# Class scores and values from the transposed local output, residual rows copied, new orders on all engines

## The chip, the cores and the metric

One core of a Trainium2 chip runs the whole kernel, all in fp32 (the large products as three products of rounded parts). The metric is the device time of one execution in microseconds (us), the median over runs of the same program.

## What is computed

A small vision tower on 64 images. Patches are embedded by a convolution (256 channels, 6 x 6 patches of each image used); each 3 x 3 window is pooled by attention into one of 4 rows per image ("local output"), a class token attends to these 4, and the 6 tokens of each image go through attention and a top-2 mixture of 8 experts. The part that the change touches, in the reference's words:

```python
local_out = red + agg @ la_proj_w + la_proj_b
gq = (_ln(cls, ga_ln_q_g, ga_ln_q_b) @ ga_wq).reshape(b, H8, DH)
gkv = _ln(local_out, ga_ln_kv_g, ga_ln_kv_b) @ ga_wkv      # keys and values of the class attention
gattn = softmax(einsum('bhd,bhnd->bhn', gq * scale, gk))
gagg = einsum('bhn,bhnd->bhd', gattn, gv).reshape(b, 1, C)
cls_out = cls + gagg @ ga_proj_w + ga_proj_b
patch_out = local_out @ mod_w + mod_b
```

The rows patch_out, cls_out and cls_tok are normalised, go through the attention over 6 tokens, and are added to its projection as the residual.

## The kernel before

The program is written out by hand for five engines; each runs its own list in order, and semaphores say what it waits for. Rows lie on 128 partitions. There are 18 patch tiles (TILES) in 6 groups of three; 9 tiles make a window (wt 0 and 1). The 8 PSUM banks are used one after the other by a table, FILLS: `wait_full` waits until a named use of a bank is filled, `wait_copied` and `wait_free` until it, or the use before it, has been read out.

**To about 81 us.** TensorE takes a group of convolutions (`conv`, L435), turns the group (`turn_group`, L459) and computes keys and values (`keys_values`, L512). ScalarE rounds the patches (L918), copies convolution rows out (L896), turned rows (L937) and keys/values scaled by rstd (L957). VectorE computes the low parts (`patches_lo`, L1398 and L1400; `turned_lo`, L1421), moments (L1293), the window scores (L1345, L1347), softmax weights (`window_weights`, L1358 to L1362) and value products (L361). GpSimd sums windows and takes the root of each variance (L1183). The window mean is normalised on VectorE (L1307), turned (`window_query_turn`) and multiplied into the query (`window_query`, L492). `class_query` (L529) and `class_keys` (L539) fold the class query into a vector per head, u.

**The tail, 81 to 131.5 us.** `tail_agg` (L553) sums and turns the value products, `local_rows` (L578) and `local_columns` (L588) give the local output both ways round, `patch_rows` (L598) the rows of patch_out. The local output is also normalised into poolnorm, turned (`tail_pool`) and scaled by ScalarE into poolT (L992), from which TensorE computes the class scores (`global_scores`, L626) and values (`global_values`, L636). VectorE does the class softmax (L1565 to L1574) and weighs the values (L1577), `global_aggregate` (L647) sums them, `class_rows` (L657) gives cls_out. Each of the three row tiles is normalised (`in_normalise`), turned (`turn_in`) and multiplied into queries, keys and values (`tile_qkv`, L735). The attention goes in three blocks of tokens, (0, 1, 2), (3, 4) and (5): products (L382), dots (L1508), scores (L1514 to L1521) on VectorE, exponential on ScalarE (L1084), weights (`att_weights`, L1529 to L1534), then values (L373): tokens 1, 2, 0, 3 and a part of 5 on GpSimd, the rest on VectorE. Meanwhile `out_begin` computes the three residual sums once more in the banks (L595, L598, L654, L657, L673). `turn_context` (L751) and `out_proj` (L760) add the attention's result to them. `turn_mid` and `router` (L774) follow, with two spare matmuls, `keep_clock` (L781), ahead of the last router step.

**Experts, from 131.5 us.** Eight experts, gate and up products (L846) and down products (L859), with VectorE, ScalarE and GpSimd preparing weights beside them.

On ScalarE the order around the tail is, in the program's words:

```python
keys_values_copy(5)
for c in range(CC):
    aggregate_copy(0, c)
window_exp(1)
copy_pair(LOT_BANK[0], "loT0", loT[:, 0, :, :])
```

and on GpSimd the values wait for a block's weights:

```python
pool.wait_ge(att_step[0], ATT)
for t in (1, 2, 0):
    values(t)
```

## Time and profile before

| | |
|---|---|
| median of 3 runs | 232.03 us (231.34 to 233.36) |
| the profiled execution | 232.45 us |
| its span, first to last instruction | 230.7 us |
| busy: TensorE matmul / VectorE / ScalarE / GpSimd | 92% / 66% / 46% / 32% |
| mean granted TensorE clock | 0.975 |
| chain that ended last, by engine | PE 70%, DVE 11%, DMA 9%, ACT 4% |

PE is TensorE's matmuls, PEld its weight loads, DVE is VectorE, ACT ScalarE, POOL GpSimd. An fp32 matmul of the program stands as two passes in the trace, so x4 there is two matmuls. Times count from the start of the span. A group's line gives its first start and the time that it covers; what stands in square brackets is the idle time ahead of it and who ended it. Ends of matmuls are modelled and overlap the next one, so the pieces of the chain are the better measure of how fast TensorE gets on.

### The profile page before, as it was taken

The page shows a single profiled execution, that of the slowest core. Times are in us where ns is not written, and L with a number is a line of the kernel's source. Part 1 is how long each engine was busy: PE and PEld are TensorE (multiplying, and loading weights), DVE is VectorE, ACT ScalarE, POOL GpSimd, SP SyncE. Part 2 cuts the span into 40 slices and gives each one's busy share as a digit, 9 for nine tenths or more (in the row PEclk, how much of TensorE's full clock was granted, in tenths as well). Part 3 has the DMA queues.
Part 4 walks back from the last instruction along what each step waited for, and adds up shares of the span by engine and source line. Part 5 has one row for each costly group of instructions (what it writes and reads, how often), then busy time and mean ns, then how long its engine had stood idle before and what let it go on. Part 6 is the DMA issues. An engine that isn't in the chain of part 4 may idle for free.

```text
span 230.7 us, 4046 instructions
## 1 busy us (share of the span) xinstructions
PE 211.1 (92%) x1390; PEld 197.8 (86%) x1390; DVE 151.3 (66%) x362; ACT 105.5 (46%) x234; POOL 74.6 (32%) x91
## 2 busy tenths in 40 slices
PE   2899999999959999986995999999999999999983
PEld 2798979888948898875983899999999999999983
...
GB/s 222 345 387 373 334 50 3 3 0 147 394 9 0 0 3 0 3 1 0 0 0 0 3 1 151 124 273 21 254 53 219 19 254 58 215 3 0 0 0 68
DMA packets 4890, 23.01 MB, mean 100 GB/s; under 512 B 694, under 2 KB 2444, under 8 KB 3724
## 3 DMA queue, kind: packets, MB, share of 16 engines
...
## 4 chain that ended last, share of the span: by engine, by line
PE 70%; DVE 11%; DMA 9%; ACT 4%; issue 2%; POOL 1%; SPq 0%; ACTq 0%; DVEq 0%
PE bank L846 26%; PE bank L859 15%; DMA raw<-xb 7%; PE bank L512 6%; PE bank L435 5%; DMA raw<-xa 2%; PE bank L735 2%; DVE stats L1293 2%; PE bank L751 2%; PE bank L553 2%; PE bank L598 2%; DVE split L1398 1%; PE bank L459 1%; PE bank L760 1%; DVE kv_rows L1345 1%
## 5 line engine op out<-in xcount | busy, mean ns | idle before, releaser
L846 PE MATMUL bank<-split 128*128 128x322 f32 x384 | 61.5, 322 | 0.0
L846 PEld LDWEIGHTS bank<-split 128*128 128x128 f32 x384 | 60.2, 197 | 0.0
L1278 POOL TENSOR_TENSOR split<-raw,split 128x256 fp32r<-128x256 f32 x32 | 28.9, 905 | 61.2 <-DVE split L1616 61.2
L859 PE MATMUL bank<-split 128*128 128x256 f32 x288 | 36.0, 283 | 0.6 <-DVE split L1669 0.6
L859 PEld LDWEIGHTS bank<-split 128*128 128x128 f32 x288 | 35.3, 192 | 0.8 <-DVE split L1669 0.8
L1183 POOL TENSOR_TENSOR rstd<-veps,mhalf 128x1 f32<-128x1 f32 (+2 forms) x17 | 14.6, 859 | 48.0 <-DVE veps L1300 47.8
L435 PE MATMUL bank<-split 128*128 128x256 f32 (+1 forms) x225 | 28.2, 284 | 0.9 <-DVE split L1400 0.9
L435 PEld LDWEIGHTS bank<-split 128*128 128x128 f32 (+1 forms) x225 | 27.4, 191 | 1.6 <-DVE split L1400 1.4
L512 PE MATMUL bank<-split 128*128 128x512 f32 x108 | 26.5, 397 | 0.0
L1150 ACT ACTIVATE vprod<-bank 128x322 f32<-128x322 f32 x32 | 14.0, 436 | 25.6 <-PE bank L846 25.5
L1663 DVE TENSOR_TENSOR vprod<-bank,vprod 128x322 f32<-128x322 f32 x32 | 15.8, 493 | 13.8 <-PE bank L846 9.8
L512 PEld LDWEIGHTS bank<-split 128*128 128x128 f32 x108 | 19.8, 188 | 3.9
L1158 ACT CAST split<-vprod 128x322 fp32r<-128x322 f32 x32 | 14.8, 463 | 17.1 <-DVE vprod L1663 17.0
L1611 DVE TENSOR_TENSOR split<-raw,split 128x512 fp32r<-128x512 f32 x29 | 20.1, 693 | 2.3 <-ACT split L1007 2.3
L1007 ACT CAST split<-raw 128x512 fp32r<-128x512 f32 x32 | 19.5, 612 | 2.6 <-DMA raw<-ffn_w 2.6
L1655 DVE SCALAR_TENSOR_TENSOR pe_rows<-bank,wgt,pe_rows 128x256 f32<-128x256 f32 x24 | 11.2, 479 | 11.1 <-PE bank L859 11.1
L1203 POOL TENSOR_TENSOR window<-window,pe_rows 128x256 f32<-128x256 f32 x14 | 14.6, 1042 | 8.7 <-ACT pe_rows L896 8.0
L1669 DVE TENSOR_TENSOR split<-vprod,split 128x322 fp32r<-128x322 f32 x32 | 16.0, 499 | 1.4 <-ACT split L1158 1.4
L957 ACT ACTIVATE kv_rows<-bank,rstd 128x512 f32<-128x512 f32 x18 | 12.2, 689 | 9.9 <-PE bank L512 9.7
L896 ACT COPY pe_rows<-bank 128x256 f32<-128x256 f32 x18 | 6.5, 374 | 18.0 <-PE bank L435 17.1
L450 PE MATMUL bank<-split 128*128 128x256 f32 (+1 forms) x45 | 8.3, 359 | 5.4 <-ACT split L910 5.4
L1293 DVE BATCH_NORM_STATS2 stats<-pe_rows 128x6 f32<-128x256 f32 x18 | 6.4, 412 | 10.0 <-ACT pe_rows L896 10.0
...
## 6 DMA issues: line engine op xcount, KB each, us to landing
...
```

Of the source, the lines that this page charges most:

```text
L435: mm = pe.matmul(bank[b][:, 0:C], xs[0:n, g % 2, px, a:a + P], cws[0:n, pw, k, :], start=(k == 0 and m == 0), stop=(k == len(KCH) - 1 and ...
L512: mm = pe.matmul(bank[b][:, :], lns[:, g % 2, px, a:a + P], wkvs[:, pw, aw:aw + 2 * C], start=(c == 0 and m == 0), stop=(c == CC - 1 and m ...
L846: mm = pe.matmul(bank[b][:, 0:NCOL], aws[:, q, pw, a:a + P], ms[:, px, c, FIRST:ROWS], start=(c == 0 and m == 0), stop=(c == CC - 1 and m ...
L859: mm = pe.matmul(bank[b][:, 0:C], hids[:, px, s * FQ + q, a:a + P], bws[:, s, pw, q * C:(q + 1) * C], start=(q == 0 and m == 0), stop=(q = ...
L1007: act.copy(aws[:, q, HI, :], a_raw[:, slot, q, :]).then_inc(a_hi, 1)
L1158: act.copy(hids[:, HI, s * FQ + q, FIRST:ROWS], hidf[:, q % 2, :]).then_inc(hid_hi, 1)
L1183: pool.tensor_tensor(rstd[0:parts, k, 0:n], veps[0:parts, k, 0:n], mhalf[0:parts, 0:n], ALU.pow).then_inc(rstd_done, 1)
L1203: pool.tensor_tensor(redsum[:, wt, :], pe_rows[:, wt, 0, :] if n == 1 else redsum[:, wt, :], pe_rows[:, wt, n, :], ALU.add).then_inc(sum_s ...
L1278: pool.tensor_tensor(bws[:, s, LO, q * C:(q + 1) * C], b_raw[:, s, q, :], bws[:, s, HI, q * C:(q + 1) * C].bitcast(F32), ALU.subtract).the ...
L1611: dve.tensor_tensor(aws[:, q, LO, :], a_raw[:, slot, q, :], aws[:, q, HI, :].bitcast(F32), ALU.subtract).then_inc(a_split, 1)
L1663: dve.tensor_tensor(hidf[:, q % 2, :], bank[5 + q % 2][:, 0:NCOL], sg[:, q % 2, :], ALU.mult).then_inc(hid_done, 1)
L1669: dve.tensor_tensor(hids[:, LO, s * FQ + q, FIRST:ROWS], hidf[:, q % 2, :], hids[:, HI, s * FQ + q, FIRST:ROWS].bitcast(F32), ALU.subtract ...
```

## The change

- **Class scores and values.** poolnorm and poolT are gone. The scores are computed from the transposed local output loT and the vector uc, which is u scaled by the norm's gain less its mean over channels; each score is then scaled by the row's rstd on VectorE. The values use weights gwvc (scaled by the gain on ScalarE, mean taken off on VectorE, with `class_values_mean` on TensorE behind the first keys/values group), and rstd enters the softmax weights (gexr). The shift's share (bvg) is added when gaggT is written.
- **Local output.** It is computed by rows only, copied to lor by ScalarE (`local_copy`) and turned by TensorE.
- **Aggregates.** For window 0 GpSimd adds the three value products and TensorE turns one; for window 1 TensorE sums all nine positions.
- **Residual rows.** ScalarE copies each row tile out of its bank into acc (`h_copy`), GpSimd adds the bias (`residual`), and `out_begin` is one matmul of acc with the identity.
- **Orders.** The second window's query is turned after keys_values_group(3) and turn_group(5), in bank 0. window_exp(1) comes behind local_copy(0). att_weights(0) comes behind the scores of block 2. out_begin(2) comes between out_proj(1) and out_proj(2).

```diff
-QKV = {"qkv_cls": (7, (0,)), "qkv0": (0, (1, 2)), "qkv1": (0, (3, 4)), "qkv_pool": (4, (5,))}
+QKV = {"qkv_cls": (3, (0,)), "qkv0": (0, (1, 2)), "qkv1": (1, (3, 4)), "qkv_pool": (4, (5,))}
...
+    def class_keys_mean():
+        wait_copied(pe, 1, "u")
+        for c in range(CC):
+            mm = pe.matmul(bank[1][:, 0:HL], mean_w[:, :], u[:, c, :], start=(c == 0), stop=(c == CC - 1))
+        mm.then_inc(filled[1], 1)
+    def class_values_mean():
+        wait_free(pe, 7, "gwv_mean")
+        pe.wait_ge(tok_rest_in, 16)
+        for m in range(CC):
...
+                pe.matmul(bank[7][:, C + m:C + m + 1], gwv[:, c, m * P:(m + 1) * P], w_tok("gkv_b")[:, c:c + 1],
+                          start=(c == 0), stop=(c == CC - 1))
+        pe.wait_ge(gwv_scaled, 1)
+        for c in range(CC):
+            mm = pe.matmul(bank[7][:, 0:C], mean_w[:, :], gwvc[:, c, :], start=(c == 0), stop=(c == CC - 1))
+        mm.then_inc(filled[7], 1)
+    def first_aggregate():
+        pe.wait_ge(vsum_step, 2)
+        for c in range(CC):
+            turn(c, "agg0", [vprod[:, 0, c * P:(c + 1) * P]])
+    def second_aggregate():
+        for c in range(CC):
+            wait_free(pe, c, "agg1")
+        for n in range(NW):
+            if n % GT == 0:
+                pe.wait_ge(vprod_step, VSTEPS + 1 + n // GT)
+            for c in range(CC):
+                mm = pe.matmul(bank[c][:, 0:P], vprod[:, n, c * P:(c + 1) * P], ident, start=(n == 0), stop=(n == NW - 1))
...
     def local_columns(wt):
...
+        pe.wait_ge(lo_copied, wt + 1)
+        turn(LOT_BANK[wt], f"loT{wt}", [lor[:, wt, c * P:(c + 1) * P] for c in range(CC)])
+    def patch_begin(wt):
...
-        patch_sum(wt, False).then_inc(h_full, 1)
...
+        pe.matmul(bank[ROW_BANK[wt]][:, 0:C], ident, brow("mod_b"), start=True, stop=False)
...
+    def global_scores(wt):
+        wait_copied(pe, LOT_BANK[wt], f"loT{wt}")
         if wt == 0:
...
+            wait_copied(pe, 1, "u_mean")
+            pe.wait_ge(lo_copied, 1)
+        for c in range(CC):
+            mm = pe.matmul(bank[3][:, wt * HL:(wt + 1) * HL], loT[:, wt, c, :], uc[:, c, :], start=(c == 0), stop=(c == CC - 1))
         if wt == 1:
             mm.then_inc(filled[3], 1)
...
+    def global_values():
+        wait_free(pe, 4, "gv")
+        wait_copied(pe, 7, "gwv_mean")
+        for wt in range(2):
+            for c in range(CC):
+                mm = pe.matmul(bank[4][:, wt * C:(wt + 1) * C], loT[:, wt, c, :], gwvc[:, c, :], start=(c == 0), stop=(c == CC - 1))
+        mm.then_inc(filled[4], 1)
...
     def out_begin(j):
         wait_normed(pe, f"in{j}")
-        if j < 2:
-            patch_sum(j, True)
-        else:
-            class_sum(True)
-        pe.matmul(bank[ROW_BANK[j]][:, 0:C], ident, brow("bp"), start=False, stop=False)
+        pe.wait_ge(residual_done, j + 1)
+        pe.matmul(bank[ROW_BANK[j]][:, 0:C], ident, acc[:, j, :], start=True, stop=False)
...
     keys_values_group(0)
+    class_values_mean()
     conv_group(3)
...
     class_column()
-    keys_values(GT * 3)
-    keys_values(GT * 3 + 1)
+    keys_values_group(3)
+    turn_group(5)
     window_query_turn(1)
-    keys_values(GT * 3 + 2)
+    keys_values(GT * 4)
     window_query(1)
-    turn_group(5)
-    pe.wait_ge(tok_rest_in, 16)
     class_query()
-    keys_values_group(4)
+    keys_values(GT * 4 + 1)
+    keys_values(GT * 4 + 2)
     class_keys()
     keys_values_group(5)
...
-    tail_agg(0, range(GT))
+    class_keys_mean()
+    first_aggregate()
     local_begin(0)
     local_rows(0)
+    local_begin(1)
     local_columns(0)
-    local_begin(1)
+    patch_begin(0)
     patch_rows(0)
+    global_scores(0)
     pe.wait_ge(att_in, 16)
     pe.wait_ge(tok_cols, 1)
+    second_aggregate()
+    patch_begin(1)
+    local_rows(1)
+    turn_in(0)
+    local_columns(1)
+    global_scores(1)
     qkv("qkv_cls")
-    tail_agg(1, (*range(GT), *range(2 * GT, NW)))
-    tail_pool(0)
-    local_rows(1)
-    local_columns(1)
-    global_scores(0)
-    turn_in(0)
-    tail_pool(1)
-    global_values(0)
-    global_scores(1)
-    global_values(1)
-    tile_qkv(0, "qkv0")
+    global_values()
     patch_rows(1)
     global_aggregate()
+    class_begin()
     class_rows()
+    tile_qkv(0, "qkv0", 0)
     turn_in(1)
-    tile_qkv(1, "qkv1")
+    tile_qkv(0, "qkv0", 1)
+    tile_qkv(1, "qkv1", 0)
     turn_in(2)
+    tile_qkv(1, "qkv1", 1)
     tile_qkv(2, "qkv_pool")
     out_begin(0)
     out_begin(1)
-    out_begin(2)
     pe.wait_ge(pool_values, BLOCKS[0][1])
     turn_context(0, 3)
     out_proj(0, [(3, "ctx0")])
...
     turn_context(2, 1)
     out_proj(1, [(4, "ctx1")])
+    out_begin(2)
     out_proj(2, [(3, "ctx0"), (1, "ctx2")])
...
+    def local_copy(wt):
+        act.wait_ge(lo_full, wt + 1)
+        act.copy(lor[:, wt, :], bank[LO_BANK[wt]][:, 0:C]).then_inc(lo_copied, 1)
+    def h_copy(j):
+        act.wait_ge(stats_done, LNS.index(f"in{j}") + 1)
+        rows = slice(0 if j < 2 else B, P)
+        act.copy(acc[rows, j, :], bank[ROW_BANK[j]][rows, 0:C]).then_inc(h_copied, 1)
+    def class_values_scaled():
+        act.wait_ge(tok_rest_in, 16)
+        for c in range(CC):
+            ins = act.activation(gwvc[:, c, :], gwv[:, c, :], ACT.Identity, scale=w_tok("gkv_g")[:, c:c + 1])
+        ins.then_inc(gwv_scaled, 1)
...
+    class_values_scaled()
...
     turned(4)
-    keys_values_copy(3, 0)
-    keys_values_copy(3, 1)
-    two_pieces(2, "redT1", redT, "q_g", "q_b")
-    keys_values_copy(3, 2)
+    keys_values_copy(3)
+    turned(5)
+    two_pieces(0, "redT1", redT, "q_g", "q_b")
+    keys_values_copy(4, 0)
     query_copy(1)
-    turned(5)
-    keys_values_copy(4)
+    keys_values_copy(4, 1)
+    keys_values_copy(4, 2)
...
         aggregate_copy(0, c)
+    local_copy(0)
     window_exp(1)
     copy_pair(LOT_BANK[0], "loT0", loT[:, 0, :, :])
-    qkv_copy("qkv_cls")
     weights_hi(0, 1, None)
     weights_hi(0, 2, None)
+    h_copy(0)
     act.copy(gsplit[:, HI, :, :], gate).then_inc(gate_hi, 1)
-    normalise(poolnorm[:, :], bank[LO_BANK[0]][:, 0:C], "pool0").then_inc(drained[LO_BANK[0]], 1)
     aggregate_copy(1, 0)
-    wait_full(act, 2, "poolT0")
-    patch_columns(0, 0, 2, 0)
-    patch_columns(0, 1, 2, P).then_inc(drained[2], 1)
     in_normalise(0)
+    local_copy(1)
+    hT_copy(0)
     copy_pair(LOT_BANK[1], "loT1", loT[:, 1, :, :])
-    hT_copy(0)
-    wait_full(act, 0, "poolT1")
-    patch_columns(1, 0, 0, 0).then_inc(drained[0], 1)
-    act.wait_ge(gstep, 2)
-    act.activation(gexp[:, :, :], gsub[:, :, :], ACT.Exp).then_inc(gexp_done, 1)
+    act.wait_ge(gstep, 3)
+    act.activation(gexp[:, :, :], gsc[:, :, :], ACT.Exp).then_inc(gexp_done, 1)
+    act.wait_ge(gexp_done, 1)
+    for wt in range(2):
+        k = LNS.index(f"pool{wt}")
+        ins = act.activation(gexr[:, wt, :], gexp[:, wt, :], ACT.Identity, scale=rstd[:, k, 0:1])
+    ins.then_inc(gexp_done, 1)
+    qkv_copy("qkv_cls")
+    h_copy(1)
+    in_normalise(1)
+    h_copy(2)
+    hT_copy(1)
     qkv_copy("qkv0")
-    wait_full(act, 2, "gagg")
-    act.copy(gaggT[:, :, B:P], bank[2][:, 0:CC * B].rearrange("p (c b) -> p c b", c=CC)).then_inc(drained[2], 1)
-    in_normalise(1)
-    hT_copy(1)
+    qkv_copy("qkv1")
+    qkv_copy("qkv_pool")
     attention_exp(0)
-    qkv_copy("qkv1")
-    wait_full(act, 1, "in2")
-    act.copy(hT[:, T - 1, 0, :, :], spread(bank[1][:, B:P], 1, 2)).then_inc(drained[1], 1)
-    qkv_copy("qkv_pool")
     down_hi(0)
...
+    def residual(j):
+        pool.wait_ge(h_copied, j + 1)
+        pool.tensor_tensor(acc[:, j, :], acc[:, j, :], brow("bp"), ALU.add).then_inc(residual_done, 1)
+    pool.wait_ge(vprod_step, VSTEPS)
+    for n in range(1, GT):
+        pool.wait_ge(vsum_step, n - 1) if n > 1 else None
+        pool.tensor_tensor(vprod[:, 0, :], vprod[:, 0, :], vprod[:, n, :], ALU.add).then_inc(vsum_step, 1)
+    pool.tensor_copy(acc[0:B, 2, :], clsb[0:B, :])
     reciprocal_root("pool0", 1)
-    negative_mean("pool0")
     reciprocal_root("in0", 1)
     negative_mean("in0")
+    residual(0)
     reciprocal_root("pool1", 1)
     weights_lo(0)
     weights_lo(1)
     reciprocal_root("in1", 1)
     negative_mean("in1")
+    residual(1)
     reciprocal_root("in2", 1)
+    residual(2)
...
+        if wt:
+            window_weights(0)
...
+    def class_values_centred():
+        wait_full(dve, 7, "gwv_mean")
+        dve.tensor_copy(bvg[:, :], bank[7][:, C:C + CC])
+        for c in range(CC):
+            ins = dve.tensor_tensor(gwvc[:, c, :], gwvc[:, c, :], bank[7][:, 0:C], ALU.subtract)
+        ins.then_inc(drained[7], 1)
...
     group_moments(3)
+    class_values_centred()
     patches_lo(4)
...
     group_moments(5)
-    window_weights(0)
+    turned_lo(4)
     window_mean(1)
-    turned_lo(4)
...
+    wait_full(dve, 1, "u_mean")
+    dve.tensor_tensor(uc[:, :, :], u[:, :, :], spread(bank[1][:, 0:HL], 1, CC), ALU.subtract).then_inc(drained[1], 1)
     window_weights(1)
     value_products(1, 0)
     value_products(1, 1)
-    value_sums(1, 1, VSTEPS + 2)
     value_products(1, 2)
     local_moments(0)
     row_moments(0)
...
+    wait_rstd(dve, "pool1")
+    k = LNS.index("pool0")
+    pair = rstd[:, k:LNS.index("pool1") + 1:LNS.index("pool1") - k, 0]
+    dve.tensor_tensor(gsc[:, 0:2, :], bank[3][:, 0:2 * HL].rearrange("p (w h) -> p w h", h=HL),
+                      spread(pair, 2, HL), ALU.mult).then_inc(drained[3], 1)
+    wait_copied(dve, 3, "gs")
+    dve.tensor_copy(gsc[0:B, 2:4, :], gsc[B:P, 0:2, :])
+    dve.tensor_copy(gsc[B:P, 2:4, :], gsc[0:B, 0:2, :]).then_inc(gstep, 1)
...
     row_moments(1)
+    wait_full(dve, 1, "gagg")
+    dve.tensor_tensor(gaggT[:, :, :].rearrange("p c (s b) -> p c s b", s=2),
+                      spread(bank[1][:, 0:CC * B].rearrange("p (c b) -> p c b", c=CC), 2, 2),
+                      spread(spread(bvg[:, :], 2, 2), 3, B), ALU.add).then_inc(drained[1], 1)
+    row_moments(2)
+    dve.wait_ge(h_copied, RT)
+    normalise("in2", [bank[ROW_BANK[2]][:, 0:C]], [inn[:, 2, :]])
+    wait_full(dve, 2, "in2")
+    dve.tensor_copy(hT[:, T - 1, :, :, :].rearrange("p c s b -> p (c s b)"), bank[2][:, 0:2 * P]).then_inc(drained[2], 1)
     attention_products(dve, 0, ("qkv_cls", "qkv0")).then_inc(qk_dve, 1)
     att_dots(0)
-    row_moments(2)
     att_scores(0)
-    normalise("in2", [bank[ROW_BANK[2]][:, 0:C]], [inn[:, 2, :]])
-    att_weights(0)
-    wait_full(dve, 2, "in2")
-    dve.tensor_copy(hT[:, T - 1, 1, :, :], spread(bank[2][:, B:P], 1, 2)).then_inc(drained[2], 1)
     attention_products(dve, 1, ("qkv_cls", "qkv0", "qkv1")).then_inc(qk_dve, 1)
     att_dots(1)
     att_scores(1)
     attention_products(dve, 2, ("qkv_pool", "qkv1")).then_inc(qk_dve, 1)
     att_dots(2)
     att_scores(2)
+    att_weights(0)
     att_weights(1)
     att_wait(1, ATT)
     values(4)
```

Three places show how rows move. First TensorE, behind the convolutions, from the class token's columns (crow) to the last two keys/values groups (split 128x512). Before:

```order
L521 MATMUL bank<-con,crow 128x2 x2
L512 MATMUL bank<-split 128x512 x12
L459 MATMUL bank<-con,window 128x128 x2
L512 MATMUL bank<-split 128x512 x6
L492 MATMUL bank<-tok,redT 128x256 x2
L459 MATMUL bank<-con,pe_rows 128x128 x6
L529 MATMUL bank<-clsT,tok 128x1 x4
L512 MATMUL bank<-split 128x512 x18
```

and now:

```order
L533 MATMUL bank<-con,crow 128x2 x2
L524 MATMUL bank<-split 128x512 x18
L471 MATMUL bank<-con,pe_rows 128x128 x6
L471 MATMUL bank<-con,window 128x128 x2
L524 MATMUL bank<-split 128x512 x6
L504 MATMUL bank<-tok,redT 128x256 x2
L541 MATMUL bank<-clsT,tok 128x1 x4
L524 MATMUL bank<-split 128x512 x12
```

The turn of the window mean (con,window) has moved behind six more keys/values matmuls and behind the turn of group 5 (con,pe_rows), and one keys/values tile stands between it and the query (tok,redT).

Second ScalarE, behind the last keys/values copies. Before (pr is the window's exponential, loT the transposed local output):

```order
L968 ACTIVATE aggT<-bank,bv 128x128 x2
L1001 ACTIVATE pr<-scs 128x72
L997 COPY loT<-bank 128x256
L1076 COPY kv_rows<-bank 64x64
L1077 COPY kv_rows<-bank 64x64
L1078 COPY kv_rows<-bank 128x64
```

and now (lor is the local output's rows):

```order
L969 ACTIVATE aggT<-bank,bv 128x128 x2
L992 COPY lor<-bank 128x256
L1013 ACTIVATE pr<-scs 128x72
L1009 COPY loT<-bank 128x256
L1019 CAST split<-raw 128x512 x2
```

The copy of the local output's rows stands ahead of the exponential, where only the two aggregate copies stood.

Third VectorE, in the attention over tokens; the sizes tell the blocks apart (128x72 is block 0, 128x80 block 1, 128x48 block 2; d, r and the step behind them are the weights). Before, from block 0's scores on:

```order
L1514 SCALAR_TENSOR_TENSOR kv_rows<-kv_rows,con 128x72
L1518 TENSOR_REDUCE m<-kv_rows 128x24
L1521 TENSOR_TENSOR kv_rows<-kv_rows,m 128x72
L1307 TENSOR_SCALAR pe_rows<-bank,mv,rstd 128x256
L1529 TENSOR_REDUCE d<-kv_rows 128x24
L1532 RECIPROCAL r<-d 128x24
L1534 TENSOR_TENSOR kv_rows<-kv_rows,r 128x72
L1587 COPY tok<-bank 128x128
L382 TENSOR_TENSOR vprod<-kv_rows 128x640
```

and now, from block 2's products on:

```order
L394 TENSOR_TENSOR vprod<-kv_rows 128x384
L1540 TENSOR_REDUCE kv_rows<-vprod 128x48
L1546 SCALAR_TENSOR_TENSOR kv_rows<-kv_rows,con 128x48
L1550 TENSOR_REDUCE m<-kv_rows 128x8
L1553 TENSOR_TENSOR kv_rows<-kv_rows,m 128x48
L1561 TENSOR_REDUCE d<-kv_rows 128x24
L1564 RECIPROCAL r<-d 128x24
L1566 TENSOR_TENSOR kv_rows<-kv_rows,r 128x72
```

Block 0's weights, which stood ahead of block 1's products, now stand behind the scores of block 2.

## Rows read from the trace of the kernel before

**Rows 1.** The page's first view: busy time, share of the span, instructions by engine.

```profile
PE 211.1 (92%) x1390; PEld 197.8 (86%) x1390; DVE 151.3 (66%) x362; ACT 105.5 (46%) x234; POOL 74.6 (32%) x91
```

**Rows 2.** Pieces of the chain that ended last, 44 to 123 us: start, us, what.

```profile
44.05 3.59 PE bank L435 x30
...
69.23 0.88 PE bank L492 x4
70.13 0.38 ACT window L946
...
71.10 0.79 PE bank L529 x8
...
122.99 0.42 DVE split L1542
```

**Rows 3.** Timeline, the start and 33 to 67 us: start, us, instructions, [idle before].

```profile
4.58 2.29 PE L450 MATMUL bank<-split 128*128 128x256 f32 x9 [4.58 <-ACT split L910]
...
33.62 5.64 PE L435 MATMUL bank<-split 128*128 128x256 f32 x45 [0.52 <-DVE split L1400]
...
41.35 1.75 DVE L1398 TENSOR_TENSOR split<-raw,split 128x1536 fp32r<-128x1536 f32 x1
...
66.01 0.80 DVE L1307 TENSOR_SCALAR window<-window,mv,rstd 128x256 f32<-128x256 f32 x1 [0.67 <-POOL rstd L1183]
...
67.42 0.41 PE L459 MATMUL bank<-con,window 128*128 128x128 f32 x2 [2.56 <-DVE split L1421]
```

**Rows 4.** Timeline, window 1's exponential and the weights behind it.

```profile
83.40 0.26 ACT L1001 ACTIVATE pr<-scs 128x72 f32<-128x72 f32 x1 [0.48 <-DVE scs L1354]
...
83.70 0.28 DVE L1358 TENSOR_REDUCE ssum<-pr 128x8 f32<-128x72 f32 x1 [0.33 <-ACT pr L1001]
```

**Rows 5.** Timeline, GpSimd's values for block 0 and VectorE's last in2 copy.

```profile
106.82 2.36 POOL L373 TENSOR_TENSOR window<-kv_rows 128x256 f32<-128x256 f32 x3
106.90 0.29 DVE L1587 COPY tok<-bank 128x128 f32<-128x128 f32 x1 [0.16 <-PE bank L459]
```

**Rows 6.** Pieces of the chain that ended last, 81 us to the first experts.

```profile
81.15 1.34 PE bank L553 x12
...
87.99 2.69 PE bank L553 x24
...
114.19 1.35 PE bank L751 x12
...
128.62 1.91 PE bank L781 x4
...
131.60 13.46 PE bank L846 x72
...
149.38 7.19 PE bank L846 x48
```

**Rows 7.** Groups of VectorE instructions by line, 99 to 119 us: busy us, mean ns.

```profile
L382 DVE TENSOR_TENSOR vprod<-kv_rows 128x576 f32<-128x576 f32 (+2 forms) x3 | 2.3, 776 | 0.7 <-ACT kv_rows L1079 0.7
L1508 DVE TENSOR_REDUCE kv_rows<-vprod 128x72 f32<-128x576 f32 (+2 forms) x3 | 2.1, 709 | 0.1
...
L1518 DVE TENSOR_REDUCE m<-kv_rows 128x24 f32<-128x72 f32 (+2 forms) x3 | 0.8, 255 | 0.1
...
L1521 DVE TENSOR_TENSOR kv_rows<-kv_rows,m 128x72 f32<-128x72 f32 (+2 forms) x3 | 0.7, 227 | 0.1
L1514 DVE SCALAR_TENSOR_TENSOR kv_rows<-kv_rows,con 128x72 f32<-128x72 f32 (+2 forms) x3 | 0.7, 224 | 0.1
```

**Rows 8.** Stretches of 1 us: length, busy (x started) of each engine, PEclk, DMA share, GB/s.

```profile
10.00:11.00 1.00, 1.00 (x7) 1.00 0.99 391
...
12.00:13.00 1.00, 1.00 (x11) 1.00 1.04 430
```

```profile
127.00:128.00 1.00, 0.83 (x4) 0.83 (x5) 0.54 (x2) 0.49 (x2) 0.04 (x1) 0.51 0.00 0
...
136.00:137.00 1.00, 1.00 (x6) 1.00 (x5) 0.99 (x3) 0.60 (x2) 0.33 (x1) 0.50 0.00 0
137.00:138.00 1.00, 1.00 (x7) 1.00 (x7) 0.03 (x1) 0.63 (x2) 0.59 (x1) 0.87 0.02 8
```

200 lines of the change are left out of this document (72 added, 128 removed).

## The prediction

> **What bounds the kernel now.** I read the page's head first, then the chain that ended last, then the timeline from 26 to 137 us, then single stretches. TensorE is busy 92% of the span [rows 1]. To about 50 us convolutions and keys/values keep it fed. From 50 to 67 us the chain lies on VectorE, and TensorE idles 2.56 us, to 67.4, for the second window's query [rows 3]. From 81 to 131.6 us stands the tail (aggregates, local output, class attention, token attention, router), a weave of short steps. From 131.6 us on the experts are TensorE alone, and the change does not touch them; a later start of the experts is a later end. So the question is when the tail ends, and at what clock. The granted clock falls to half at 127.0 us and is back in full at 137.1 [rows 8], after a stretch of transposes and router in which TensorE waited more than it worked. Before that it was held through every idle piece behind the start, the longest being those 2.56 us.
>
> **1. Class values prepared early.** Behind the first keys/values group TensorE gets 8 passes of one column (0.79 us) and 4 of 256 columns (0.88) [rows 2]. Of these 1.67 us, 0.52 lie in the idle piece in front of the third convolution group [rows 3]: that group ends 1.15 us later. ScalarE's two scalings come before, while keys/values run, and cost nothing there; without that cover they would cost about 1 us. VectorE then does group_moments(3) 1.15 us later and has about 1.0 us more (a small copy, two 128x256 subtractions out of a bank, 0.42 each [rows 2]) ahead of patches_lo(4), whose first part ran at 41.35 [rows 3]. The split is done at 45.65, where it was 43.5. Convolution 12 started at 44.05 behind TensorE's own work [rows 2]; now it waits for the split. Sum +1.6 us, and from 50 us on VectorE passes it on whole. Bounds: 0.6 if the VectorE piece hides, 2.7 (1.67 + 1.0) if nothing does; 1.6 is what the queues' order gives.
>
> **2. The query's turn moved.** The idle 2.56 us [rows 3] and the 0.42 us in which TensorE waits for ScalarE's query copy [rows 2] are filled with work that is ready: the whole of keys_values_group(3), turn_group(5), one tile of group 4. VectorE does turned_lo(4) first and puts window_weights(0) (0.7 us) under GpSimd's root, for which it idled 0.67 us ahead of a 0.80 us step [rows 3]. The normalised row is ready at 68.85; TensorE, itself 1.6 us late, comes to it at 68.25: 0.6 us idle remain, and 0.1 ahead of class_keys. Sum 0.7 - 2.98 = -2.3 us. The last keys/values tile ends at 80.5 us, where it was 81.15 [rows 6]. Bounds: -3.0 (nothing remains) and 0 (VectorE's own chain as late as before).
>
> **3. The exponential behind the local copy.** This wait is new. On ScalarE window_exp(1) stands behind local_copy(0), which needs both aggregates copied. TensorE's second transpose for them needs bank 1, which only VectorE's uc step frees, and uc stands behind score_maximum(1). So: maximum and difference done 82.65 (0.7 earlier than before), uc 82.9, transpose 83.15, copy 83.6, local_begin and local_rows 84.5, local_copy 85.0, exponential 85.3. Before, the exponential hung on the scores alone and VectorE's window_weights(1) began at 83.70 [rows 4]. Now it begins at 85.3: +1.6 us. Queued behind the waiting exponential are loT0 and two expert weights on ScalarE, and on VectorE everything. The three value products are no longer added up there, so TensorE takes nine positions for six: 36 passes for 24, at 2.69 / 24 = 0.112 us [rows 6], 4.03 us from 87.25. agg1 ends at 91.3, where it was 90.7: +0.6 net of all so far. Bounds for this point: 0 and +2.5.
>
> **4. Class attention.** Gone are the poolnorm rows, four transposes, six poolT copies, half the score matmuls and the repeated mod and gproj sums. With the same durations local_rows(1) ends at 92.8, local_copy 93.2, loT1 94.3, scores 94.8, gprod 98.4 (this includes 0.9 us for the two small VectorE copies and the exponential's scaled pair), patch_rows(1) 98.5, class_rows 100.8, in2's transposes 103.95, its copy 104.45. Before, VectorE's part of that copy ended at 107.2 [rows 5]. So the attention can start 2.7 us earlier; as +0.6 came in, this point alone is worth -3.3. qkv_pool ends on TensorE at 105.45. out_begin(0) and (1) are one matmul each (0.43, half of four 256-column passes [rows 2]), where three full sums reached to 114.19 [rows 6]. TensorE is through at 106.3, 7.9 us earlier than before.
>
> **5. What is late next.** turn_context(0) waits for GpSimd's values of tokens 1, 2, 0, and they wait for att_weights(0). Before, that ran right behind block 0's scores: GpSimd began at 106.82 and ended at 109.2 [rows 5], far ahead of TensorE. Now it stands behind products, dots and scores of all three blocks: 2.3 + 2.1 + 0.8 + 0.7 + 0.7 = 6.6 us [rows 7] and 0.2 between them, from 104.45 to 111.25. Then weights to 112.05 and GpSimd 2.36 us to 114.45. turn_context(0) starts at 114.5, not 114.19: +0.3. The gain of point 4 turns into an idle piece of 8.2 us on TensorE. The later values are there about a microsecond before TensorE asks. out_begin(2), moved between the last projections, adds 0.43. The schedule alone: +0.7 us, with bounds of -1 and +2.5 from the points above.
>
> **6. The clock.** In the first convolutions, after no matmul at all, TensorE began at 4.58 us [rows 3] and did 7 passes of 256 columns in the microsecond to 11 us, 11 in that to 13 [rows 8]. After idleness it thus took 6.4 us to the upper level (2.4 GHz from 1.2), though that stretch's row prints 1.00. The other case, 127.0 to 137.1, took 10.1 us. Four passes took 1.91 us at half clock [rows 6] against 0.88 [rows 2]; I count a factor of 2. If the lower level meets turn_context(0) and lasts 6.4 us: context 2.7 for 1.35 us, copy 0.5, projection 1.9 for 0.88, 1.3 us of the next contexts: 1.35 + 1.0 + 0.65 = +3.0 us. Bounds: 0 (clock held; below nothing it cannot go, TensorE being at its upper level there now) and 8.0 (all TensorE work to the last projection at half speed). 3.0 rests on the row that also follows idleness, and the gap is three times the longest that the clock was held through.
>
> The Trainium skill ("TensorE: Matmul & The Clock Gate", section "What's actually happening") says that the throttled state is the default and that activity releases it. By that rule the gap costs its 3.0 us and the change comes out slower; without it the sum is +0.7. The trace agrees in that the first passes are slow, but no gap of this length with matmuls on both sides stands in it.
>
> **Sum.** To the start of the attention: +1.6 - 2.3 + 1.3 - 3.3 = -2.7 us; the shorter out_begin gives 5.2 more, and the wait for GpSimd takes all back, to +0.3. With 0.43 and 3.0: +3.7 us. The profiled execution took 232.45 us (span 230.7 and 1.75 around it), 0.42 above the median of the runs: 236.15, or 235.7 as a median.
>
> **Rivals.**
> A. The clock is held through the gap. For it: it held through 2.56 us. Against: the gap is three times that. 232.03 + 0.7 = 232.7.
> B. Not slower: the clock falls in the gap and costs 3.0, but the dense contexts behind it carry it through the slack, so that the half clock of 127 to 137 us is not paid. That stretch costs now 1.0 (the four L781 passes), about 0.9 in the router and 13.46 - 1.5 x 7.19 = 2.7 us in the first experts [rows 6], 4.6 in all. 232.7 + 3.0 - 4.6 = 231.1. It decides if the stretch between last projection and experts runs at full clock. Against: that slack keeps its steps.
> C. The clock never falls: 232.7 - 4.6 = 228.1. Against it stand both observations.
> D. Contexts and projections with their copies never bring the clock back before the experts: 232.7 + 8.0 = 240.7. For it: from 127.0 us it took 10.1 us, with TensorE hardly idle.
>
> **How the numbers follow.** Forecast 0.42 and D 0.15 are slower, A 0.18 and B 0.15 within 1%, C 0.10 faster. So faster by over 1% (under 229.7) 0.10, within it 0.33, slower (over 234.35) 0.57; 1% is about what a measurement of this kernel can tell from no change. The range leaves out C and most of D: 230.6 to 240.0. Within the likeliest case it is 234 to 238: a microsecond either way in my steps, 1.3 to 5 us of clock.
>
> **What would show it.** Right: an idle piece of 7 to 9 us on TensorE ahead of the first context, ended by GpSimd's values, with half clock behind it; out_begin(1) done near 106; the second exponential some 1.5 us later and released by the local copy; the last keys/values tile 0.3 to 1 us earlier; experts starting near 135. Wrong: att_weights(0) done before 110, contexts at full clock, or experts starting before 131.

## The result: 241.2 us, slower by 3.8%, and the profile after

| | before | after |
|---|---|---|
| median of the runs | 231.69 us (4 runs, 230.26 to 233.36) | 241.21 us (4 runs, 239.24 to 244.37) |
| ratio, 95% interval | | 1.038, 1.027 to 1.049 |
| profiled execution, its span | 232.45, 230.7 us | 239.24, 237.5 us |
| granted TensorE clock, mean | 0.975 | 0.957 |

The forecast was 235.7 us with a range of 230.6 to 240.0; the sign is right, the size is not. The runs of after spread by 5 us. The profiled execution is their fastest, so a span that is 6.8 us longer stands here for a median that is 9.5 us longer (0.8 of the difference is that the profiled execution of before lay above its own median).

The page's busy times (share of the span, instructions) after, to be held against [rows 1]:

```profile
PE 209.0 (88%) x1358; PEld 194.3 (82%) x1358; DVE 153.3 (65%) x364; ACT 105.2 (44%) x234; POOL 76.7 (32%) x96
```

TensorE has less to do and ends later, so waits must say where the time went. The view of what TensorE waited for (us in all, times, longest) has three entries of over 1.8 us that before has not in it:

```profile
PE bank L748 <- POOL window L385: 8.7, 1, 8.7
...
PE bank L524 <- DVE gwvc L1467: 2.4, 1, 2.4
PE bank L471 <- DVE uc L1578: 1.9, 1, 1.9
```

The timeline of TensorE after puts them in their places (start, us, what, [idle before <- releaser]):

```profile
28.00 4.34 PE L524 MATMUL bank<-split 128*128 128x512 f32 x18
...
42.52 4.34 PE L524 MATMUL bank<-split 128*128 128x512 f32 x18 [2.38 <-DVE gwvc L1467]
46.70 3.75 PE L447 MATMUL bank<-split 128*128 128x256 f32 x30
...
69.92 0.44 PE L471 MATMUL bank<-con,window 128*128 128x128 f32 x2 [0.22 <-DVE window L1331]
...
84.09 0.33 PE L471 MATMUL bank<-con,vprod 128*128 128x128 f32 x1 [1.85 <-DVE uc L1578]
84.97 1.93 PE L607 MATMUL bank<-tok,aggT 128*128 128x256 f32 x4
...
119.44 2.93 PE L748 MATMUL bank<-con,window 128*128 128x128 f32 x12 [8.68 <-POOL window L385]
122.94 1.13 PE L757 MATMUL bank<-att,pe_rows 128*128 128x256 f32 x4 [0.57 <-ACT pe_rows L1103]
123.90 3.51 PE L748 MATMUL bank<-con,window 128*128 128x128 f32 x30
```

The first line is the first keys/values group, which in before starts later:

```profile
28.77 4.34 PE L512 MATMUL bank<-split 128*128 128x512 f32 x18
```

The chain that leads to it begins with the transfer of the input, and over the 15 profiles of this document its start lies between 28.0 and 30.6 us (28.0 to 29.9 in the seven of the changed kernel with at most one edit), and none of the experiments' edits stands ahead of it. So the starts in two profiles can differ by a microsecond or more for no reason in the edit.

Read the rest against before. Convolution 12 starts at 46.70, not at 44.05 [rows 2]: 2.7 us late, or 3.6 us late when counted from the first keys/values group. The turn at 67.42 with 2.56 us of idle time [rows 3] has now 0.22. The first context starts at 119.44, not 114.19 [rows 6]: 5.25 us late. And the chain that ended last, at the experts (start, us, what):

```profile
129.59 0.23 PE bank L471 x2
...
136.13 1.91 PE bank L778 x4
138.05 1.07 PE bank L771 x6
139.12 12.73 PE bank L846 x72
```

They start at 139.12, not at 131.60 [rows 6]. The 7.5 us of this point, less 0.7 that the first 72 expert matmuls win back (12.73 us for 13.46), are the 6.8 us of the span.

The granted clock in stretches of one microsecond after (length, TensorE busy with matmuls started, clock, DMA share, GB/s):

```profile
81.00:82.00 1.00, 1.00 (x9) 1.00 0.00 0
82.00:83.00 1.00, 0.24 (x2) 1.00 0.00 0
83.00:84.00 1.00, 0.00 (x0) 1.00 0.00 0
84.00:85.00 1.00, 0.80 (x4) 1.00 0.00 0
85.00:86.00 1.00, 1.00 (x3) 0.55 0.00 0
...
88.00:89.00 1.00, 1.00 (x5) 0.75 0.00 0
...
115.00:116.00 1.00, 0.00 (x0) 0.91 0.00 0
116.00:117.00 1.00, 0.00 (x0) 0.50 0.00 0
...
122.00:123.00 1.00, 0.43 (x3) 0.68 0.00 0
123.00:124.00 1.00, 1.00 (x5) 1.00 0.00 0
```

There are two stretches at the lower level (1.2 GHz) that before has not: one behind the 1.85 us in which TensorE waits for `uc`, one from inside the long gap to the end of context 0. A third, 10 us from 132 us, answers to that of [rows 8].

On VectorE after, the class aggregation and the first attention product, with what GpSimd does beside them:

```profile
97.75 2.49 POOL L1254 TENSOR_TENSOR split<-raw,split 128x512 fp32r<-128x512 f32 x2
...
98.10 0.94 DVE L1597 COPY gsc<-gsc 64x16 f32<-64x16 f32 x1
99.06 1.21 DVE L1598 COPY gsc<-gsc 64x16 f32<-64x16 f32 x1
...
108.39 0.42 DVE L1623 COPY tok<-bank 128x256 f32<-128x256 f32 x1 [0.83 <-PE bank L471]
108.43 1.28 POOL L1254 TENSOR_TENSOR split<-raw,split 128x512 fp32r<-128x512 f32 x1
108.74 1.58 DVE L394 TENSOR_TENSOR vprod<-kv_rows 128x576 f32<-128x576 f32 x1
```

Two copies of 16 elements take 0.94 and 1.21 us, and in2's copy, which lets the attention begin, ends at 108.8, where it was 107.2 [rows 5].

### The profile page after: what moved, and what is told of

Same layout as the page of the kernel before. It is cut to its first block, busy times and chain, and to the rows that moved or that the text cites. A ratio compares the mean times of both kernels' runs of the same rounds, so it can differ in the third digit from the quotient of the medians.

```text
span 237.5 us, 3996 instructions
## 1 busy us (share of the span) xinstructions
PE 209.0 (88%) x1358; PEld 194.3 (82%) x1358; DVE 153.3 (65%) x364; ACT 105.2 (44%) x234; POOL 76.7 (32%) x96
## 4 chain that ended last, share of the span: by engine, by line
PE 70%; DVE 17%; ACT 3%; issue 3%; DMA 2%; SPq 2%; POOL 1%; ACTq 0%; DVEq 0%
PE bank L846 25%; PE bank L859 14%; PE bank L447 9%; PE bank L524 5%; PE bank L748 3%; DMA raw<-xb 2%; DVE stats L1317 2%; PE bank L589 2%; PE bank L471 2%; DVE split L1421 1%; PE bank L607 1%; DVE vprod L394 1%; PE bank L757 1%; DVE kv_rows L1371 1%; SPq L368 1%
## 5 line engine op out<-in xcount | busy, mean ns | idle before, releaser
L846 PE MATMUL bank<-split 128*128 128x322 f32 x384 | 60.8, 320 | 0.0
L447 PE MATMUL bank<-split 128*128 128x256 f32 (+1 forms) x225 | 28.4, 285 | 0.4 <-DVE split L1423 0.4
L1196 POOL TENSOR_TENSOR rstd<-veps,mhalf 128x1 f32<-128x1 f32 (+2 forms) x17 | 12.7, 748 | 41.1 <-DVE veps L1324 40.8
L1703 DVE TENSOR_TENSOR vprod<-bank,vprod 128x322 f32<-128x322 f32 x32 | 15.8, 493 | 13.5 <-PE bank L846 9.5
L1019 ACT CAST split<-raw 128x512 fp32r<-128x512 f32 x32 | 19.5, 613 | 2.2 <-DMA raw<-ffn_w 2.2
L748 PE MATMUL bank<-con,window 128*128 128x128 f32 x42 | 6.4, 320 | 8.7 <-POOL window L385 8.7
```

The source lines that it names most:

```text
L447: mm = pe.matmul(bank[b][:, 0:C], xs[0:n, g % 2, px, a:a + P], cws[0:n, pw, k, :], start=(k == 0 and m == 0), stop=(k == len(KCH) - 1 and ...
L846: mm = pe.matmul(bank[b][:, 0:NCOL], aws[:, q, pw, a:a + P], ms[:, px, c, FIRST:ROWS], start=(c == 0 and m == 0), stop=(c == CC - 1 and m ...
L1019: act.copy(aws[:, q, HI, :], a_raw[:, slot, q, :]).then_inc(a_hi, 1)
L1703: dve.tensor_tensor(hidf[:, q % 2, :], bank[5 + q % 2][:, 0:NCOL], sg[:, q % 2, :], ALU.mult).then_inc(hid_done, 1)
```

## The experiments

Five theories were to be told apart, one for each loss: V (bank 7 waits for VectorE's `class_values_centred`), U (`uc` stands too far back on VectorE), P (GpSimd beside the two small copies), W (`att_weights(0)` too late), C (the clock). Each of the first four has an edit of one or two lines. The ratios are against before, run beside each of them. All "from the changed kernel" below is against its second set of runs, 241.54 us, with before at 231.76 beside it. P, C and all that follows ran on other chips, with before at 232.10 to 232.55, so a microsecond between these sets says nothing. Where the intervals of the ratios overlap, as they do for V, U and P, the verdict rests on the trace, and best on the time from one mark of the program to the next.

**The changed kernel again, on the chip of the next three.**

> The changed kernel once more, as the yardstick for the three beside it. It should come out 7 to 10 us above the kernel before (238.5 to 242 us), with an idle piece of 8 to 9 us on TensorE ahead of the first context, and half clock when the contexts start. If the first comparison was one of unlucky executions, it comes out under 237.

Measured: 241.54 us, ratio 1.042 (1.031 to 1.053), span 239.8. The same three waits stand in it with the same lengths, but one more low-clock stretch, behind the first of them:

```profile
43.30 5.93 PE L524 MATMUL bank<-split 128*128 128x512 f32 x18 [2.38 <-DVE gwvc L1467]
```

5.93 us, where the same 18 matmuls took 4.34 in the first profile. The same idle piece is followed by a lower clock in one execution and not in another. That makes 1.6 of the 2.3 us between the two spans; the other 0.8 is a first keys/values group that starts later (28.78 for 28.00). The times of the single runs go with their mean clock: 239.24 us at 0.957, 240.8 to 241.6 at 0.950, 244.37 at 0.937.

**W: the first attention weights early.**

```diff
             att_scores(0)
+            att_weights(0)
...
             att_scores(2)
-            att_weights(0)
```

> One edit: VectorE does att_weights(0) right behind the scores of block 0 again. Theory W (the late weights of block 0 hold the first context): weights(0) end near 113 instead of 117, GpSimd's values near 115.5, the first context starts 3.5 to 4 us earlier, the idle piece shrinks from 8.7 to about 5 us, and the whole is 3 to 5 us faster than the changed kernel. Rival (the attention as a whole is late because the class attention ended late; the order in it only moves the wait): the later blocks get late by what block 0 gains, and the end moves by less than 1 us.

Measured: 238.09 us, 1.027 (1.015 to 1.038), span 236.3.

```profile
117.68 2.73 PE L748 MATMUL bank<-con,window 128*128 128x128 f32 x12 [4.75 <-POOL window L385]
```

The gap is 4.75 us instead of 8.7 and context 0 starts 4.0 us earlier than in the repeated run (121.72). W holds, for 3.4 us of the time: the four runs (236.7 to 238.3) all lie below those of the repeated kernel (240.8 to 241.6). 4.75 us of gap stay although nothing is out of order any more: VectorE and GpSimd need them behind in2's copy.

**V: the centring ahead of the moments.**

```diff
-            group_moments(3)
             class_values_centred()
+            group_moments(3)
```

> One edit: VectorE centres the class values ahead of group_moments(3) and not behind it; it was idle there. Theory V (bank 7 is held by the mean of the class values, so the fourth keys/values tile waits for the centring): TensorE's idle piece of 2.4 us ahead of keys_values_group(1) goes, convolution 12 starts about 2.8 us earlier, and as that delay was passed on whole by VectorE the last keys/values tile ends 2.4 to 2.8 us earlier, the kernel 2 to 3 us faster. Rival (my sum: TensorE's added passes and VectorE's added steps cost 1.6 us wherever they stand): at most 1 us is won at the last keys/values tile.

Measured: 239.71 us, 1.037 (1.024 to 1.051), span 238.0.

```profile
41.80 4.38 PE L524 MATMUL bank<-split 128*128 128x512 f32 x18
...
121.02 2.07 PE L757 MATMUL bank<-att,pe_rows 128*128 128x256 f32 x4 [0.57 <-ACT pe_rows L1103]
122.88 5.20 PE L748 MATMUL bank<-con,window 128*128 128x128 f32 x30
```

The wait is gone, and from the start of the first keys/values group to convolution 12 it takes 16.1 us for 18.7: V holds, with 2.6 us. The rival, which hangs on absolute starts, would be misled here: the last keys/values tile ends only 0.7 us earlier than in the first profile of after, since this one's first keys/values group starts 1.9 us later. Context 0 starts at 117.52, 1.9 us earlier than in the first profile and 4.2 earlier than in the repeated run, which has its extra low-clock stretch. But here the clock does not come back within context 0: the projection takes 2.07 us for 1.13, the next contexts 5.20 for 3.51, and from context 0 to the experts it is 22.1 us for 19.5, as much as V gave. In this execution nothing is left of it; the median is 1.8 us lower.

**U: `uc` ahead of the last scores** (the wait for bank 1 and the subtraction).

```diff
+            wait_full(dve, 1, "u_mean")
+            dve.tensor_tensor(uc[:, :, :], u[:, :, :], spread(bank[1][:, 0:HL], 1, CC), ALU.subtract).then_inc(drained[1], 1)
             position_scores(2 * GT + 2)
...
-            wait_full(dve, 1, "u_mean")
-            dve.tensor_tensor(uc[:, :, :], u[:, :, :], spread(bank[1][:, 0:HL], 1, CC), ALU.subtract).then_inc(drained[1], 1)
```

> One edit: VectorE writes uc ahead of the last position's scores, so bank 1 comes free while the last keys are being copied. Theory U (uc behind score_maximum holds the second transpose of agg0, with it local_copy(0), the exponential of window 1, and by the idle piece of 1.9 us the clock): transposes of agg0 run together at about 82.3, the clock stays up over 85 to 89 us, window_weights(1) starts at 84.5 to 85.5 instead of 87.5, and agg1 ends 2 to 3 us earlier; the whole is 2 to 3 us faster. Rival: the exponential is late for local_copy alone and the clock falls anyway; then less than 1 us.

Measured: 237.69 us, 1.025 (1.009 to 1.042), span 235.2.

```profile
82.55 0.73 PE L471 MATMUL bank<-con,vprod 128*128 128x128 f32 x2
83.83 1.10 PE L607 MATMUL bank<-tok,aggT 128*128 128x256 f32 x4
```

Both transposes run without a break, and the local rows take 1.10 us, at the full clock, where after shows 1.93 and the repeated run 1.79. U holds. From the first transpose to the second aggregation it takes 5.1 us, for 8.0 in the repeated run: 3 us, of which 1.85 are the wait and 1.2 the clock behind it (from the local rows to the aggregation 3.80 for 4.93 to 5.04 us). The median falls by 3.85; this profile is also without the low clock behind the 2.38 us wait that the repeated run has.

**P: GpSimd out of the way.**

```diff
-            weights_lo(0)
-            weights_lo(1)
...
             residual(2)
+            weights_lo(0)
+            weights_lo(1)
```

> GpSimd's two products weights_lo(0) and weights_lo(1) go behind residual(2) instead of ahead of it, so that nothing of GpSimd lies beside VectorE's two 64x16 copies of the class aggregation. Theory P (those copies took 0.94 and 1.21 us because GpSimd worked beside them): the copies take 0.2 to 0.3 us each, the class output and with it the class path ends some 1.5 us earlier, and the first attention products start that much earlier; span -1 to -2 us against the changed kernel. Rival (the copies are that long because of what they read, or because of their own waits): they stay at 0.9 to 1.2 us, span unchanged, and residual(2), now earlier, changes nothing.

Measured: 240.06 us, 1.033 (1.030 to 1.037), span 235.6 in its profiled execution, the fastest of six.

```profile
97.80 0.17 DVE L1597 COPY gsc<-gsc 64x16 f32<-64x16 f32 x1
97.98 0.17 DVE L1598 COPY gsc<-gsc 64x16 f32<-64x16 f32 x1
...
107.44 0.75 DVE L394 TENSOR_TENSOR vprod<-kv_rows 128x576 f32<-128x576 f32 x1
```

0.17 us each: P holds, with 1.8 us at the copies and 0.8 at the first product. Not all of it gets through: counted from the second aggregation, the first product starts 1.0 us earlier and context 0 1.6 us earlier (27.9 for 29.5). Here the idle piece ahead of the second transpose has its 1.85 us as before, and the clock stays full behind it.

**All four edits together.**

> The changed kernel with all four single edits: att_weights(0) right behind att_scores(0), class_values_centred ahead of group_moments(3), uc ahead of the last position_scores, weights_lo behind residual(2). If the costs are separate they add: -3.4, -1.8, -3.9 and about -1.5 from the changed kernel's 241.5 us make 231 us, the time of before or just under. If they share one slack (TensorE's half clock comes somewhere in the tail whatever is mended ahead of it), the sum falls short: 234 to 236 us, with 10 to 14 us at half clock still in the trace. First context matmul expected near 112 us in the first case, past 114 in the second.

Measured: 231.67 us, 0.999 (0.996 to 1.003): the four losses add, and the change without them has before's time. Context 0 starts at 109.26 behind 4.49 us of gap; the half clock lasts from 107 to 118 us and again from 124 to 135.

**C: the gap filled**, in the changed kernel alone.

```diff
             out_begin(1)
+            wait_copied(pe, 3, "qkv_cls")
+            keep_clock(3, 18)
```

> 18 matmuls of the kind that keep_clock issues, into bank 3 where nothing is read, stand behind out_begin(1), in the gap in which TensorE waits 8.7 us for the first attention weights. They compute nothing that is used. Clock theory (the gap costs 1.6 us more than its length, since context 0 runs at half clock): the granted clock stays full through the gap, context 0 takes 1.35 to 1.5 us instead of 2.93, the span falls by 1.5 us, or by more if the half clock after out_begin(2) also gets shorter. Rival (the wait alone is the loss): context 0 is faster, but the later half-clock stretch grows by as much and the span is unchanged within 0.5 us. If the 18 overrun the gap, context 0 starts later than 119.4.

Measured: 239.60 us, 1.031 (1.027 to 1.034), span 238.0.

```profile
113.42 7.93 PE L778 MATMUL bank<-att,con 128*128 128x256 f32 x36
122.27 1.60 PE L748 MATMUL bank<-con,window 128*128 128x128 f32 x12 [0.91 <-POOL window L385]
```

The span is 1.8 us shorter than the repeated run's, though context 0 starts half a microsecond later (so does the first keys/values group): it takes 1.60 us for 2.93, and the next half-clock stretch is 7 us long, not 10. From context 0 to the experts it is 17.7 us for 19.5. The clock theory holds, and the clock was 1.8 us of the loss.

**The late weights in the kernel before.**

```diff
-            att_weights(0)
...
             att_scores(2)
+            att_weights(0)
             att_weights(1)
```

> The kernel before, with one edit of the change alone: att_weights(0) behind att_scores(2). In before TensorE has class work until context 0 starts at 114.19 us. Theory S (the late weights cost only because the change has moved TensorE's work out from in front of them): the weights come 2 to 3 us later than before, context 0 starts up to 3 us later, and the span grows by 0 to 3 us. Rival W' (the order costs the same in both kernels): +3.4 us or more. If before had slack of more than 3 us at this place, nothing changes.

Measured: 236.22 us, 1.019 (1.015 to 1.022), span 232.9.

```profile
116.60 0.60 PE L751 MATMUL bank<-con,window 128*128 128x128 f32 x3 [1.33 <-POOL window L373]
```

Context 0 waits 1.33 us for GpSimd, where it waited for nothing, and starts 2.4 us later; the other 1.1 come from a low clock at 66 to 71 us, ahead of the edit. From the second aggregation to context 0 the order costs 1.5 us here and 3.9 in the changed kernel, where TensorE has no work left to cover it: at this place theory S holds. For the whole time it is not shown. The median is up by 3.8 us, which is what W' said, and even the runs of before with the same low mean clock (0.966 to 0.970; 232.4 to 234.3 us) lie below all four of these (234.65 to 236.99). The profiled execution is the fastest of the four, and what the other three lose beyond it stands in no trace.

**All four, and the rest of the gap filled:** `keep_clock(3, 9)` where the run above has 18.

> The changed kernel with all four single edits, and 9 matmuls of keep_clock's kind (0.44 us each, their results used by nothing) in the 4.5 us in which TensorE still waits for the first attention weights. Clock theory: TensorE is at half clock from 107 to 118 us without them (10.2 us, a loss of some 5 us); with them the contexts run at full clock, context 0 takes 1.35 to 1.6 us instead of 2.93 and context 1 and 2 are back at 0.112 us for a matmul, the experts start 3 to 4 us earlier, and the time is 227 to 229 us, 1 to 2% under before. Rival (GpSimd sets the contexts: it makes the attention weights of blocks 1 and 2 while TensorE computes context 0): TensorE is faster and then waits for the window products; the gain is under 1 us, 231 us.

Measured: 229.43 us, 0.992 (0.988 to 0.995). The contexts run at full clock, and GpSimd becomes late in turn, as the rival had it:

```profile
108.96 1.60 PE L748 MATMUL bank<-con,window 128*128 128x128 f32 x12 [0.61 <-POOL window L385]
111.13 1.13 PE L757 MATMUL bank<-att,pe_rows 128*128 128x256 f32 x4 [0.57 <-ACT pe_rows L1105]
113.66 3.62 PE L748 MATMUL bank<-con,window 128*128 128x128 f32 x30 [1.40 <-POOL window L385]
```

The gain, 2.2 us, lies between the two: 1.40 us of what the clock gives go into that new wait, which the run without the filling has not.

**The gate's two waits filled too.**

```diff
             turn_mid(0, 3)
+            wait_copied(pe, 0, "qkv0")
+            keep_clock(0, 2)
...
             router(0, 3)
+            keep_clock(0, 3)
```

> As the one before, and 2 and 3 more of those matmuls, into a bank that is done with, in the two waits of the gate's path (1.01 us before router(0), 1.45 us behind it), ahead of the half-clock stretch in which the first experts begin in every trace so far. If these short waits are what brings the clock down there, the 10 us stretch (half of it a loss of some 5 us) goes and the time is 222 to 225 us. Rival: the gate's own small matmuls (128x8 outputs) and the waits of the first expert bring it down anyway; then nothing or up to 1.5 us is lost by the added work: 227 to 231 us.

Measured: 227.22 us, 0.980 (0.975 to 0.984), 2% faster than before. The mean clock over the whole program is 1.000:

```profile
126.39 1.11 PE L778 MATMUL bank<-att,con 128*128 128x256 f32 x4
127.15 0.92 PE L771 MATMUL bank<-gsplit,split 128*128 128x8 f32 x6
127.92 3.84 PE L851 MATMUL bank<-split 128*128 128x322 f32 x24
132.40 7.42 PE L851 MATMUL bank<-split 128*128 128x322 f32 x48 [0.63 <-DVE vprod L1708]
```

With the waits filled the stretch is gone, so they brought the clock down, and that part of the theory holds. Its time, 222 to 225 us, is not reached; 227.2 lies where the rival had it. The four passes in front take 1.11 us for 2.05, but the 72 expert matmuls take 11.9 us from first to last for 12.7 to 13.5: I had charged half of the 10 us as loss, and these matmuls lose less than half of their speed at the lower clock (next run).

**The kernel before, filled at the same two waits.**

```diff
             turn_mid(0, 3)
+            wait_copied(pe, 0, "qkv1")
+            keep_clock(0, 2)
...
             router(0, 3)
+            keep_clock(0, 3)
```

> The kernel before, with the same 2 and 3 matmuls in the same two waits of the gate's path (1.01 us and 1.45 us) and nothing else. It isolates what the half-clock stretch 127 to 138 us costs the kernel before. If the waits bring it about: stretch gone or under 4 us, experts' first group of 72 in 8 to 9 us instead of 13.46, time 227 to 228 us. If not: the stretch stays at 10 us and the time within 1 us of 231.7.

Measured: 229.39 us, 0.986 (0.982 to 0.990): the stretch is gone, and 2.7 us are gained, less than the 4 expected, for the same reason. The first experts of before,

```profile
131.46 8.80 PE L846 MATMUL bank<-split 128*128 128x322 f32 x40
```

and of this one,

```profile
131.41 3.84 PE L849 MATMUL bank<-split 128*128 128x322 f32 x24
```

show the 0.22 and the 0.16 us for a matmul.

**The exponential first**, in the mended and filled kernel.

```diff
+            window_exp(1)
             local_copy(0)
-            window_exp(1)
```

> The run with everything mended and filled, with one more edit: ScalarE makes the exponential of the window scores of tile 1 ahead of the copy of the local rows, as the kernel before has it, and not behind it. Theory of the prediction (the place of the exponential sets the second aggregation, 1.6 us charged in the changed kernel): the exponential is made 0.7 us earlier here and the time falls by 0.5 to 0.7 us. Rival (TensorE is busy with the local columns until the aggregation begins, whatever the exponential does): VectorE's products are 0.7 us earlier, the aggregation's first matmul starts behind L634 as before, and the time is the same within 0.3 us.

Measured: 227.85 us, 0.981 (0.975 to 0.987), against 0.980.

```profile
83.96 0.26 ACT L1018 ACTIVATE pr<-scs 128x72 f32<-128x72 f32 x1 [0.91 <-DVE scs L1385]
...
86.63 0.51 PE L634 MATMUL bank<-uc,loT 128*128 128x8 f32 x4
86.99 4.26 PE L589 MATMUL bank<-con,vprod 128*128 128x128 f32 x36
```

The exponential follows its scores by 0.03 us, not 0.68, and the aggregation starts 3.79 us behind the local rows, where it was 3.80. The rival is right: the place of the exponential costs nothing here. In the changed kernel itself it was not tried, but its trace says the same: the exponential runs at 87.21, VectorE's first product is ready near 89.2, and TensorE, at work since 87.55, comes to the aggregation at 89.98.

**The kernel before, filled ahead of the second window query too.**

```diff
+            wait_free(pe, 0, "agg0")
+            for _ in range(5):
+                pe.matmul(bank[0][:, 0:C], ident, wq[:, 0, :], start=True, stop=True)
             window_query_turn(1)
```

> The kernel before, filled at the gate as in the run before it, and with 5 more such matmuls into bank 0 in TensorE's 2.56 us wait ahead of the second window query's turn at 67.4 us. No half clock should be left in it. If the half clock at 68 to 72 us of the run filled at the gate alone was worth its 1.7 us, this one takes 227.5 to 228 us, the same as the mended and filled change (227.2): then the whole of what that one gained is the clock, and the change as such is worth nothing. If the filling only moves the wait (TensorE is not the bound there), it stays at 229.4 us and the change as such is worth 2 us.

Measured: 229.19 us, 0.987 (0.981 to 0.992), the same as filled at the gate alone. The filled wait shrinks to 0.39 us and the low clock behind it is gone; the run filled at the gate alone had it in its profile, at 1.6 us. But "no half clock left" is not what came: this profile has a stretch of it at 16 to 19 us, ahead of the edit. What the 2.56 us wait costs the median is therefore not settled. By the medians the mended and filled change is 2.0 us ahead of before filled alike, though the intervals overlap (0.975 to 0.984 against 0.981 to 0.992).

The starts of the main steps in four profiles give it more finely (us from one start to the next; each column adds up to its span but for rounding):

| from, to | before | after | before, both filled | changed, mended and filled |
|---|---|---|---|---|
| start of the span, first keys/values group | 28.8 | 28.0 | 29.9 | 29.6 |
| to convolution 12 | 15.1 | 18.7 | 15.0 | 16.1 |
| to the first aggregation's first pass | 37.1 | 35.2 | 37.1 | 35.2 |
| to the second aggregation | 6.9 | 8.1 | 6.9 | 5.1 |
| to context 0 | 26.2 | 29.5 | 26.2 | 24.3 |
| to the experts | 17.4 | 19.5 | 15.4 | 17.6 |
| to the end | 99.2 | 98.5 | 98.1 | 97.5 |

From the first keys/values group to the experts the mended and filled change takes 98.3 us and before filled 100.5, with no half clock in either piece: 2.2 us are the change's own, with its losses mended. Of the runs with a mean clock of 0.997 or more, the four of before filled took 227.9 to 228.2 us and the seven of the change mended and filled (with the exponential in either place) 226.6 to 228.2, with a median 1.2 us lower. So the change as such is worth between 1 and 2 us, once its four losses are mended and the waits filled.

## Why the prediction was wrong

Three steps failed. Point 1 left out the wait for bank 7, point 3 charged the exponential where the wait for `uc` and the clock behind it cost, and point 4 put the two small copies too low.

**Point 1 failed: +1.6 forecast, +2.7 measured, +3.6 when counted from the first keys/values group.** It followed convolution 12 to VectorE's split and overlooked a second reader in the same row of edits. `FILLS` gives bank 7 first to `wkv_mean`, then to the new `gwv_mean`, then to keys/values tile 3; the centring stands behind group_moments(3) and reads bank 7, so tile 3 waits for it, 2.38 us. The run with the centring first shows it: 2.6 of the 3.6 us go. The 1.0 that stays is near the 1.15 that the point had charged for TensorE's own passes; the split behind the centring held nothing up. That the bound "2.7 if nothing hides" comes so near the 2.7 measured is luck: it adds up other terms, and this profile began 0.8 us early.

**Point 2 was right.** Convolution 12 is 2.7 us late, the last keys/values tile 0.6 (81.75 for 81.15): -2.1, forecast -2.3.

**Point 3 named the wrong step, with an amount of its own.** It had bank 1 and `uc` in the chain (`uc` at 82.9, measured 83.87 with the 1.2 us by which the keys/values are later than forecast) and then charged the exponential. The last run but one shows that at nothing. What costs is the wait for `uc`, 1.85 us, and what the step left out: the clock behind it, local rows in 1.93 us for 1.10 and 0.4 more in what follows. The aggregation's 36 passes take 4.12 us, as forecast (4.03); it ends at 94.24, forecast 91.3: 1.2 came in, 1.2 are the clock, and 0.5 are small steps on the way that each took a little longer than charged.

**Point 4 was mis-sized: -3.3 forecast, about -1.9 measured.** Counted from the end of the aggregation, in2's copy ends after 14.6 us, not 13.15. The term is the two small copies, charged inside 0.9 us with the exponentials and measured at 2.15 alone; without GpSimd beside them they take 0.34. That run starts the first product 1.0 us earlier, so 1.0 of the 1.4 us is shown to be theirs, and 0.4 stays open.

**Point 5 had the mechanism, not the time.** The gap is 8.7 us for 8.2 forecast, ended by GpSimd's values, which take 2.37 us for 2.36. Context 0 starts at 119.44 for 114.5: everything in front of it was 4.3 us late (points 1, 3, 4), and the attention takes 0.6 more, with its first product at 1.58 us for 0.76. What I called "the gain of point 4 turns into an idle piece" is so: with weights early and three other edits before's time is just reached again. Of the signs given, the gap and the half clock behind it came; out_begin(1) was done at 110.8, not near 106, and the last keys/values tile came later, not earlier.

**Point 6: +3.0 forecast, +1.6 to 1.9 measured** (context 0 in 2.93 us, for 1.35 in before; the filled gap). The clock was back at 122.3, within context 0; in the run with the centring first it took all the contexts. Rival D, 240.7 us with the clock away to the experts, had nearly the time and not the reason: the experts' start is late by the schedule.

In sum the experts were forecast 3.7 us late and the profiled execution has them 7.5 late: +1.2 (bank 7, 2.0, less the start 0.8 earlier), +1.7 (clock behind `uc` 1.2, small steps 0.5), +1.4 (point 4, the small copies above all) and +0.6 (first product) were left out, and the clock in the gap fell short by 1.2; that makes 7.4, and the 0.7 that the experts win back brings it near 6.8. The further 2.7 us of the median are no step of the kernel: 0.8 by which before's profiled execution lay above its median, and 2.0 by which after's lay under its own. Its repetition shows what that 2 us can be, a low-clock stretch of 1.6 and a start 0.8 later. The range had no term for either.
